# Denominator terms ahead of a one-hot batch, and their product behind the sixth pair of edge sums

## The chip, the core and the metric

The kernel runs on one core of a Trainium2 chip. The metric is the device time of one execution in microseconds (us). Five engines work side by side and wait for each other on semaphores: TensorE (PE in the profile; its weight loads are PEld), VectorE (DVE), ScalarE (ACT), GpSimd (POOL) and SyncE (SP).

## What is computed

A graph layer over 3125 nodes of 256 features and 50000 edges sorted by target, a mixing layer of eight heads, and a mixture of sixteen experts. The layers' normalisation is left out here:

```
xn  = layernorm(x)
gnn: msgs = mlp(xn[dst]); agg = segment_sum(msgs, src, 3125); out = mlp(xn + agg)
mix: q, k, v of xn; qn = normalize(q) * scale * temperature; kn = normalize(k) * scale
     kv_mod = einsum('bhni,bhnj,bhne->bhije', kn, kn, [1, v] / N)
     kv     = einsum('bhnd,bhne->bhde', kn, [1, v] / N)
     y = 0.5 * einsum(qn, qn, kv_mod) + scale**2 * einsum(qn, kv) + scale**4 * sum([1, v] / N)
     out = (y[1:] / y[0]) @ Wproj.T + bproj
x   = x + gnn + mix
x   = x + layernorm(x + moe(layernorm(x)))      # top 2 of 16 experts
```

The first component of `y` is the denominator, by which the others are divided.

## The kernel before

The nodes lie as 125 rows by 25 tiles. After a first pass (messages, queries, keys, values, and a sort of the edges into 416 slots of 128 edges, each of one target tile) comes the stretch that the change touches: the sums of the messages over edges and the query side of the mixing layer, interleaved by hand on every engine.

The query side goes through 13 chunks `u` of two tiles, each as two halves `g` of four heads, so 26 halves; the first chunk and the last two are written out, the others are a loop on each engine. The edges go along at 16 slots, or two batches of eight, per half. Per half the engines do this:

- GpSimd issues one indirect gather per slot into one of 16 buffers (L711), and waits for the edge sum that frees it (L710).
- VectorE makes a batch's one-hot matrices, 128 x 1024 elements, from an iota and the edges' places (`hot_batch`, L1237). In a half, the batch for the first four pairs of the next half goes into buffer 0 and that for the last four pairs into buffer 1.
- PE multiplies one-hot matrices with gathered messages, three products per slot (`agg_pair`, L1791): eight pairs of slots per half, `edges(0)` to `edges(7)`, into four PSUM places. A pair waits until the add of the pair two before it is done (L1786).
- VectorE adds each pair to the node rows (`add_pair`, L1255), `adding(0)` to `adding(7)`, each waiting for the pair's sums.
- Between them run the steps of the mixing layer. PE selects query pairs (L1844), ScalarE squares them (L940), PE multiplies the squares with the key sums (`y_pairs`, L1852), four rounds `c` per half. For the half that comes next PE transposes queries (L1803, L1813), ScalarE copies them (L931, L922), PE makes the linear part (`gram_of`, L1821), VectorE multiplies it by the query (`den_terms_of`, L1307, from PSUM), PE sums that over a head and adds a constant (`den_of`, L1826 and L1827), and VectorE takes the reciprocal (`den_rcp_of`, L1312), for which `y_terms` (L1832) waits at the start of that half.

Each engine runs its instructions in the order written. On PE a half is: per round `c`, the selection of the next round, `edges(2c)`, `y_terms` (in round 0), `y_pairs`, `gram_of` (round 1) or `den_of` (round 2), `edges(2c+1)`, and then the query transposes (rounds 0 and 1) or, in every second half, the projection (L1864, round 3). On VectorE it is the eight adds with the other steps between them. `q_rows` (L1288) writes rows that ScalarE splits (L909, L914).

Of the kernel before, what the change touches and what calls it, by code (L numbers as in the profile page):

```python
# [28 lines left out]
CHUNKS = T // 2 + 1  # L29
# [199 lines left out]
def program(nc, x, src, dst, gnn_w1, gnn_b1, gnn_w2, gnn_b2, Wqkv, bqkv, Wproj, bproj, temperature,  # L229
            gate_w, gate_b, ffn_w1, ffn_b1, ffn_w2, ffn_b2, gamma, beta, out):  # L230
    ctx = ExitStack()
    with ctx:
# [53 lines left out]
        c = Region(const.tensor, edges_at, edges_at + 3 * NQ)  # L286
# [211 lines left out]
        def at(t, tiles):  # L498

            return isinstance(t, int) and t in tiles  # L500
# [556 lines left out]
        def _(dve):  # L1057
# [82 lines left out]
            half = (SLOT - 1) / 2.0  # L1140
# [93 lines left out]
            def hot_batch(n, turn):  # L1234


                dve.tensor_tensor(hot_src[:, turn, :, :], iota_r.unsqueeze(1).broadcast_to([128, GB, 128]),  # L1237
                                  edge_loc[:, bass.ds(n * GB, GB)].unsqueeze(2).broadcast_to([128, GB, 128]),
                                  ALU.is_equal).then_inc(s.hot_src_ok, 1)

            def buckets(word):
                words = nc.values_load_multi_w_load_instructions(
                    bucket_words[:, bass.ds(word, 4)], engines=[mybir.EngineType.DVE], min_val=0, max_val=2 ** 20 - 1,
                    skip_runtime_bounds_check_because="four buckets of five bits each")[1]
                return [nc.s_assert_within((w // 32 ** k) % 32, 0, NB - 1, skip_runtime_bounds_check_because="clamped to the last bucket when packed")
                        for w in words for k in range(4)]

            def add_pair(m, half, bucket):

                dve.wait_ge(s.agg_mm, m + 2)  # L1250
                for j in range(2):
                    if not at(m + j, (0,)):
                        dve.wait_ge(s.agg_add, m + j)
                    rows = node[:, bass.ds(bucket[j], 1), :].rearrange("p a c -> p (a c)")
                    dve.tensor_tensor(rows, rows, agg_ps[2 * half + j][0:P, :], ALU.add).then_inc(s.agg_add, 1)  # L1255
# [29 lines left out]
            def q_rows(u, j):  # L1285
                if not at(u, (0,)):
                    dve.wait_ge(s.qnT_mm, u * 2)
                dve.tensor_tensor(  # L1288
                    q_row[:, j, :].rearrange("p (h d) -> p h d", h=H),
                    qkv[:, bass.ds(u * 2 + j, 1), 0:D].rearrange("p a (h d) -> p (a h) d", h=H),  # L1290
                    norm[:, bass.ds(u * 2 + j, 1), 0:H].rearrange("p a h -> p (a h)").unsqueeze(2).broadcast_to([P, H, DH]),
                    ALU.mult).then_inc(s.q_row_ok, 1)
# [7 lines left out]
            def q_lows(u, j):  # L1300
                dve.wait_ge(s.q_mid_ok, u * 2 + j + 1)
                dve.tensor_tensor(q_parts[:, j, :, 2 * DH:3 * DH], q_rest[:, j, :].rearrange("p (h d) -> p h d", h=H),
                                  q_parts[:, j, :, DH:2 * DH], ALU.subtract).then_inc(s.split_ok, 1)
# [6 lines left out]
            def den_rcp_of(u, g, tiles):  # L1310
                dve.wait_ge(s.den_mm, u * 2 + g + 1)
                dve.reciprocal(den_rcp[:, g, 0:P * tiles], bank[g][:, CH:CH + P * tiles]).then_inc(s.den_rcp_ok, 1)  # L1312

            def mix_of(u, g, tiles):
                half = u * 2 + g
                dve.wait_ge(s.y_mm, half * 4 + 4)
                dve.wait_ge(s.den_rcp_ok, half + 1)
                if not at(u, (0,)):
                    dve.wait_ge(s.proj_mm, u)
                dve.scalar_tensor_tensor(mixT[:, g, 0:P * tiles], bank[g][:, 0:P * tiles], v_total[:, g:g + 1],  # L1320
                                         den_rcp[:, g, 0:P * tiles], ALU.add, ALU.mult).then_inc(s.mix_ok, 1)
# [9 lines left out]
            def add_bias(u, tiles):  # L1331
                rows = x_sb[:, bass.ds(u * 2, tiles), :]
                dve.tensor_tensor(rows, rows, bsum_bc.unsqueeze(1).broadcast_to([P, tiles, D]), ALU.add).then_inc(s.bias_ok, 1)

            def add_mix(u, tiles):
                dve.wait_ge(s.proj_mm, u + 1)
                rows = x_sb[:, bass.ds(u * 2, tiles), :]
                dve.wait_ge(s.bias_ok, u + 1)
                dve.tensor_tensor(rows, rows, bview(6, 2, D, P)[:, 0:tiles, :], ALU.add).then_inc(s.x_ok, 1)

            def q_half(u, g, tiles, ahead):
                half = u * 2 + g
                nu, ng = (u, 1) if g == 0 else (u + 1, 0)
                ntiles = tiles if g == 0 else ahead
                adds = not (at(u, (CHUNKS - 1,)) and g == 1)
                m = half * 2 * GB + 2 * GB
                bucket = buckets(half * 4 + 4) if adds else None

                def adding(k):
                    if adds:  # L1350
                        add_pair(m + 2 * k, k % 2, bucket[2 * k:2 * k + 2])

                if g and not at(u, (0,)):
                    add_mix(u - 1, 2)
                adding(0)
                if g:
                    mix_of(u, 0, tiles)
                elif at(u, (CHUNKS - 1,)):
                    mix_of(u - 1, 1, 2)
                elif not at(u, (0,)):  # L1360
                    mix_of(u - 1, 1, 2)
                adding(1)
                if g:
                    for j in range(ahead):
                        q_lows(u + 1, j)
                adding(2)
                if g == 0:
                    add_bias(u, tiles)
                if g == 0 and ahead:
                    q_rows(u + 1, 0)  # L1370
                adding(3)
                if adds and not (at(u, (CHUNKS - 1,)) and g == 0):
                    hot_batch(half * 2 + 4, 0)
                if ntiles:
                    den_terms_of(nu, ng, ntiles)
                adding(4)
                if g == 0 and ahead == 2:
                    q_rows(u + 1, 1)
                adding(5)
                if g == 0 and ahead:  # L1380
                    for j in range(ahead):
                        q_rests(u + 1, j)
                adding(6)
                if ntiles:
                    den_rcp_of(nu, ng, ntiles)
                adding(7)
                if adds and not (at(u, (CHUNKS - 1,)) and g == 0):
                    hot_batch(half * 2 + 5, 1)
# [251 lines left out]
        def _(pe):  # L1640
# [175 lines left out]
            def gram_of(u, g, tiles):  # L1816
                half = u * 2 + g
                pe.wait_ge(s.q_ld_ok, half + 1)
                if not at(u, (0,)):
                    pe.wait_ge(s.mix_ok, half - 1)  # L1820
                mm(bank[g][:, CH:CH + P * tiles], gram[:, g, :], q_lin[:, g, 0:P * tiles], start=True, stop=True).then_inc(s.gram_mm, 1)  # L1821
# [45 lines left out]
            def q_half(u, g, tiles, ahead):  # L1867
                half = u * 2 + g
                nu, ng = (u, 1) if g == 0 else (u + 1, 0)
                ntiles = tiles if g == 0 else ahead  # L1870
                sums = not (at(u, (CHUNKS - 1,)) and g == 1)

                def edges(k):
                    if sums:
                        agg_pair(half * 2 + 2 + k // 4, k // 4, k % 4, half + 2)

                for c in range(4):
                    if c < 3:
                        sel_of(u, g, c + 1, tiles)
                    elif ntiles:  # L1880
                        sel_of(nu, ng, 0, ntiles)
                    edges(2 * c)
                    if c == 0:
                        y_terms(u, g, tiles)
                    y_pairs(u, g, c, tiles)
                    if c == 1 and ntiles:
                        gram_of(nu, ng, ntiles)
                    if c == 2 and ntiles:
                        den_of(nu, ng, ntiles)
                    edges(2 * c + 1)  # L1890
                    if c == 0 and ntiles:
                        q_rows_T(nu, ng, ntiles)
                    if c == 1 and ntiles:
                        q_parts_T(nu, ng, ntiles)
                    if c == 3 and g == 0 and not at(u, (0,)):
                        project(u - 1, 2)
# [200 lines left out]
```

## Time and profile before

| what | value |
|---|---|
| median of 3 runs | 1527.55 us (1527.49 to 1528.53) |
| the profiled execution | 1531.13 us, of which its span 1529.2 us |
| PE busy | 1116.7 us, 73% |
| VectorE busy | 946.5 us, 62% |
| GpSimd busy | 953.6 us, 62% |
| ScalarE busy | 477.5 us, 31% |
| granted PE clock, mean over the span | 0.871 of 2.4 GHz |

The span is the time from the first to the last record on the core. A group of the profile joins all instructions of a source line, engine and shape, gives their busy time and mean, and the idle time of the engine just ahead of them with what ended it. The end of a PE record is modelled; starts are recorded. The name "remote" stands for a release whose source the profile doesn't know, and "issue" for time in which the engine waited for nothing that the profile shows.

### The profile page before, as it was taken

The numbers are of one execution on the slowest core, as the hardware profiler recorded it, in microseconds if no ns is written. First come the engines' busy times: TensorE is split into PE (matmuls) and PEld (weight loads), VectorE is DVE, ScalarE is ACT, GpSimd is POOL, SyncE is SP. The second block draws the span as 40 slices with busy tenths as digits, with TensorE's granted clock in tenths as the row PEclk, the third lists the DMA queues.
The fourth block names the chain that finished last, engine by engine and source line by source line (L and its number), as shares of the span: only waits on it lengthen the run. The fifth ranks groups of instructions, "written<-read, shape, count | busy, mean of one in ns | idle before, by whom it ended". The sixth has DMA issues, their size and how long they took to land.

```text
span 1529.2 us, 25432 instructions
## 1 busy us (share of the span) xinstructions
PE 1116.7 (73%) x7084; PEld 764.2 (50%) x7085; DVE 946.5 (62%) x2221; ACT 477.5 (31%) x1280; POOL 953.6 (62%) x1043
## 2 busy tenths in 40 slices
PE   3888878888856676767677677776893599999900
PEld 2655543333323444434344344444783499999900
DVE  4998989999964545555455555554356534333366
ACT  1455324555512223222222222222331023322312
POOL 4598339999976666666666666674001368755426
PEclk8999988999987978888888878888995699999955
DMA  5001000000034444444444455454462222222292
GB/s 156 26 26 36 21 19 4 0 0 0 0 90 127 135 135 125 128 133 131 132 130 128 133 155 158 132 161 95 155 200 89 85 70 69 72 71 69 62 242 97
DMA packets 57121, 145.13 MB, mean 95 GB/s; under 512 B 11117, under 2 KB 24909, under 8 KB 56944
## 3 DMA queue, kind: packets, MB, share of 16 engines
q0 software_dynamic: 33488, 101.80, 23.0%
q1 hardware_dynamic: 23584, 42.74, 9.5%
q8 instruction: 23, 0.38, 0.1%
q14 instruction: 26, 0.21, 0.0%
HBM read 124.91 MB, written 19.59 MB: 94 GB/s over the span
## 4 chain that ended last, share of the span: by engine, by line
PE 45%; DVE 19%; another core or an unknown queue 12%; issue 9%; POOL 4%; DMA 4%; ACT 3%; DVEq 3%; SPq 1%; ACTq 0%; POOLq 0%
PE bank L2043 8%; PE bank L1791 7%; PE bank L2054 7%; DVE big L1182 4%; DVE node_buf L1255 3%; PE bank L1736 3%; POOL big L639 2%; DVE big L1181 2%; PE bank L1844 2%; PE bank L1664 2%; PE bank L1852 2%; PE bank L1957 2%; PE bank L1752 2%; DMA x_buf<-x 1%
## 5 line engine op out<-in xcount | busy, mean ns | idle before, releaser
L711 POOL DMA_INDIRECT big<-msg_rows,const x416 | 428.4, 1030 | 196.0 <-issue 95.2
L1255 DVE TENSOR_TENSOR node_buf<-node_buf,bank 125x256 f32 x416 | 174.4, 419 | 284.7 <-PE bank L1791 123.7
L1791 PE MATMUL bank<-big 128*128 128x256 bf16 x1248 | 210.4, 315 | 48.7 <-DVE node_buf L1255 36.9
L1182 DVE TENSOR_SCALAR big<-bank,big 125x416 bf16<-125x416 f16 x400 | 221.1, 669 | 0.8 <-PE bank L1664 0.8
L1791 PEld LDWEIGHTS bank<-big 128*128 128x128 bf16 x1248 | 127.8, 111 | 122.5 <-DVE node_buf L1255 53.9
L696 POOL TENSOR_TENSOR big<-big 125x512 f32<-125x512 f32 x150 | 170.4, 1174 | 5.0 <-POOL big L691 2.6
L940 ACT ACTIVATE big<-bank 128x500 f32<-128x500 f32 (+1 forms) x208 | 110.0, 572 | 202.1 <-remote 116.8
L1181 DVE TENSOR_SCALAR big<-bank,big 125x128 f16<-125x128 f16 x304 | 148.9, 501 | 5.9 <-PE bank L1664 5.9
L1034 ACT ACTIVATE mid<-bank,const 128x128 f32<-128x128 f32 x256 | 73.0, 368 | 209.6 <-PE bank L2043 199.1
L1664 PE MATMUL bank<-big 125*128 125x416 bf16 x400 | 105.4, 349 | 29.9 <-DVE big L1182 20.0
L2054 PE MATMUL bank<-big,mid 128*128 x512 | 121.0, 380 | 0.0
L745 POOL DMA_INDIRECT moe_rows<-mid,const x64 | 71.7, 1121 | 76.7 <-DVE mid L1571 73.1
L2054 PEld LDWEIGHTS bank<-big,mid 128*128 128x128 f32 x512 | 92.3, 190 | 10.1 <-issue 0.2
L1664 PEld LDWEIGHTS bank<-big 125*128 125x128 f16 x400 | 37.1, 98 | 104.0 <-DVE big L1182 62.7
L1844 PE MATMUL bank<-big,const 96*128 96x250 bf16 (+1 forms) x416 | 72.2, 304 | 22.0 <-ACT big L940 15.3
L1571 DVE TENSOR_TENSOR mid<-bank,node_buf 128x256 f32<-128x256 f32 x64 | 27.2, 425 | 91.3 <-PE bank L2054 75.8
L736 POOL DMA_INDIRECT mid<-xn_rows,const x64 | 63.0, 985 | 30.1 <-issue 12.2
L1852 PE MATMUL bank<-big 128*32 128x250 f32 (+1 forms) x832 | 79.0, 424 | 3.6 <-issue 3.0
L922 ACT ACTIVATE big<-bank 96x1000 bf16<-96x1000 bf16 (+1 forms) x26 | 25.1, 967 | 177.4 <-remote 169.4
L1694 PE MATMUL bank<-mid,big 128*125 128x384 f32 x200 | 80.4, 528 | 0.0
L1826 PE MATMUL bank<-big 128*128 128x250 f32 (+1 forms) x52 | 23.1, 534 | 66.8 <-DVE big L1307 45.2
L639 POOL TENSOR_TENSOR big<-big 125x256 f32<-125x256 f32 (+1 forms) x100 | 63.2, 632 | 6.1 <-ACT big L777 0.2
(306 smaller groups left out, 2144.5 us busy)
## 6 DMA issues: line engine op xcount, KB each, us to landing
big<-L_ffn_w SPq DMA_DIRECT2D x32, 512.0 KB
big<-msg_rows,const POOLq DMA_INDIRECT x416
big<-moe_rows SPq DMA_DIRECT2D x10, 560.0 KB
msg_rows<-big SPq DMA_DIRECT2D x25, 187.5 KB
xn_rows<-mid POOLq DMA_DIRECT2D x5, 625.0 KB, 6.0
x_buf<-x SPq DMA_DIRECT2D x5, 560.0 KB
big<-xn_rows SPq DMA_DIRECT2D x5, 560.0 KB
out<-big SPq DMA_DIRECT2D x5, 560.0 KB
```

Of the source, the lines that this page charges most:

```text
L696: pool.tensor_tensor(pairs[:, h, :].rearrange("p (d i) -> p d i", i=DH), k[:, h, 0:DH].unsqueeze(1).broadcast_to([P, 16, DH]), windows(k[: ...
L711: pool.indirect_dma_start(msgs[n % (2 * GB)], None, msg_rows, bass.IndirectOffsetOnAxis(edge_idx[:, n:n + 1], 0)).then_inc(msgs_in[n % (2 ...
L940: act.activation(q_pairs[:, c % 2, 2 * b:2 * b + 2, 0:P * tiles], bview(2 + b, 2, P * tiles), ACT.Square).then_inc(s.q_pairs_ok, 1)
L1181: dve.tensor_scalar(hot_d, iota_ps[0:P, 0:128], col(slot_r), col(val_dst), ALU.is_equal, ALU.mult)
L1182: dve.tensor_scalar(hot_q, iota_ps[0:P, :], col(slot_q), col(pow_loc), ALU.is_equal, ALU.mult).then_inc(s.col_hot_ok, 1)
L1255: dve.tensor_tensor(rows, rows, agg_ps[2 * half + j][0:P, :], ALU.add).then_inc(s.agg_add, 1)
L1664: mm(sort_ps, hot_d, hot_q, skip_group_check=True, **group).then_inc(s.col_mm, 1)
L1791: last = mm(agg_ps[k % 4], hot_src[:, turn, k, :], msgs[slot][:, D * i:D * i + D], start=i == 0, stop=i == 2, skip_group_check=True)
L1844: last = mm(bview(2 + b, 2, w)[:, h % 2, :], sel[0:96, c, :], qT[:, g, w * h:w * h + w], start=True, stop=True, skip_group_check=True)
L1852: last = mm(bank[g][32 * h:32 * h + 32, 0:P * tiles], kv[:, g, c, 32 * h:32 * h + 32], q_pairs[:, c % 2, h, 0:P * tiles], start=False, sto ...
L2043: last = mm(bview(2 + j % 2, 4, 128)[:, f, :], w1_turn[j % 2][:, FF * k + 128 * f:FF * k + 128 * f + 128], tokT[:, j % 2, k, :], start=k = ...
L2054: last = mm(bank[6 + j % 2][:, 0:D], hidT[:, j % 2, c, :], w[:, D * c:D * c + D], start=c == 0, stop=c == 3)
```

## The change

Two steps change places with their neighbours, in every half; nothing is added or taken out. On VectorE, in `q_half`, the step `den_terms_of` of the coming half goes ahead of the batch into buffer 0, and this batch now stands behind `adding(4)` instead of `adding(3)`. On PE, in `q_half`, `den_of` goes behind `edges(5)` instead of ahead of it. The written-out start ahead of the first chunk is unchanged, and the last chunk has no such batch.

```diff
                 adding(3)
-                if adds and not (at(u, (CHUNKS - 1,)) and g == 0):
-                    hot_batch(half * 2 + 4, 0)
                 if ntiles:
                     den_terms_of(nu, ng, ntiles)
                 adding(4)
+                if adds and not (at(u, (CHUNKS - 1,)) and g == 0):
+                    hot_batch(half * 2 + 4, 0)
                 if g == 0 and ahead == 2:
                     q_rows(u + 1, 1)
                 adding(5)
@@
                     y_pairs(u, g, c, tiles)
                     if c == 1 and ntiles:
                         gram_of(nu, ng, ntiles)
+                    edges(2 * c + 1)
                     if c == 2 and ntiles:
                         den_of(nu, ng, ntiles)
-                    edges(2 * c + 1)
                     if c == 0 and ntiles:
                         q_rows_T(nu, ng, ntiles)
```

## Rows read from the trace of the kernel before

**Rows 1.** Windows: busy us (count) of each engine, granted clock, DMA share.

```profile
core 0: us, PE busy (x) PEld busy (x) DVE busy (x) ACT busy (x) POOL busy (x), PEclk, DMA share, GB/s
...
434.00:1084.00 650.00, 457.84 (x3142) 280.10 (x3143) 338.23 (x669) 166.13 (x342) 428.73 (x417) 0.83 0.46 133
```

**Rows 2.** Groups by line, 434 to 1084 us: busy, mean ns, idle before.

```profile
L711 POOL DMA_INDIRECT big<-msg_rows,const x416 | 428.4, 1030 | 196.0 <-issue 95.2 <-PE bank L1791 58.2 <-remote 42.5
...
L1255 DVE TENSOR_TENSOR node_buf<-node_buf,bank 125x256 f32 x416 | 174.4, 419 | 284.7 <-PE bank L1791 123.7 <-remote 104.7 <-DVE node_buf L1255 33.0
...
L1826 PE MATMUL bank<-big 128*128 128x250 f32 (+1 forms) x52 | 23.1, 534 | 66.8 <-DVE big L1307 45.2 <-issue 21.6
```

**Rows 3.** Timeline of one half, g = 0: start, us, engine, line, idle before.

```profile
821.02 0.82 PE L1791 MATMUL bank<-big 128*128 128x256 bf16 x6
...
824.51 0.42 DVE L1255 TENSOR_TENSOR node_buf<-node_buf,bank 125x256 f32 x1 [1.66 <-PE bank L1791]
...
825.14 0.42 DVE L1255 TENSOR_TENSOR node_buf<-node_buf,bank 125x256 f32 x1 [0.21 <-DVE node_buf L1255]
825.48 1.22 DVE L1237 TENSOR_TENSOR big<-const 128x1024 bf16<-128x1024 f16 x1
826.14 1.38 POOL L711 DMA_INDIRECT big<-msg_rows,const  x1 [0.30 <-issue]
826.62 0.47 DVE L1307 SCALAR_TENSOR_TENSOR big<-bank,big 128x250 f32<-128x250 f32 x1
...
827.15 1.20 PE L1826 MATMUL bank<-big 128*128 128x250 f32 x2 [3.22 <-DVE big L1307]
...
828.60 1.46 PE L1791 MATMUL bank<-big 128*128 128x256 bf16 x6
...
830.32 0.42 DVE L1255 TENSOR_TENSOR node_buf<-node_buf,bank 125x256 f32 x1 [3.23 <-PE bank L1791]
...
830.99 0.42 DVE L1255 TENSOR_TENSOR node_buf<-node_buf,bank 125x256 f32 x1 [0.25 <-issue]
...
831.33 0.42 DVE L1288 TENSOR_TENSOR big<-big 125x256 f32 x1
...
831.74 0.42 DVE L1255 TENSOR_TENSOR node_buf<-node_buf,bank 125x256 f32 x1
...
831.93 1.49 PE L1791 MATMUL bank<-big 128*128 128x256 bf16 x6
832.37 0.42 DVE L1255 TENSOR_TENSOR node_buf<-node_buf,bank 125x256 f32 x1 [0.21 <-DVE node_buf L1255]
...
834.35 1.46 PE L1791 MATMUL bank<-big 128*128 128x256 bf16 x6
...
837.30 1.72 DVE L1312 RECIPROCAL big<-bank 128x250 f32<-128x250 f32 x1
...
839.09 0.67 PE L1832 MATMUL bank<-big 128*128 128x250 f32 x2
```

**Rows 4.** The same timeline, the half before it (g = 1).

```profile
803.80 0.42 DVE L1255 TENSOR_TENSOR node_buf<-node_buf,bank 125x256 f32 x1 [0.21 <-issue]
...
805.28 0.47 DVE L1307 SCALAR_TENSOR_TENSOR big<-bank,big 128x250 f32<-128x250 f32 x1
805.66 0.41 DVE L1255 TENSOR_TENSOR node_buf<-node_buf,bank 125x256 f32 x1
...
805.80 0.82 PE L1826 MATMUL bank<-big 128*128 128x250 f32 x2 [3.73 <-DVE big L1307]
...
806.88 1.46 PE L1791 MATMUL bank<-big 128*128 128x256 bf16 x6
```

**Rows 5.** All gathers of line 711: duration in ns (min/median/max), first and last start.

```profile
L711 POOL DMA_INDIRECT big<-msg_rows,const x416: 940/946/1927, 433.9 to 1056.4; - x139
```

**Rows 6.** Windows of 4 us behind the wait of `den_of`, columns as in group 1.

```profile
758.00:762.00 4.00, 3.44 (x32) 2.08 (x30) 1.57 (x4) 2.06 (x4) 3.09 (x4) 1.00 0.45 135
...
829.00:833.00 4.00, 2.93 (x14) 1.78 (x13) 2.01 (x5) 2.86 (x6) 2.06 (x3) 0.50 0.35 104
```

**Rows 7.** Timeline, the wait of `den_of` in an earlier half.

```profile
756.77 0.69 PE L1826 MATMUL bank<-big 128*128 128x250 f32 x2 [0.80 <-DVE big L1307]
```

## The prediction

> **What bounds the kernel now.** I read the windows by stage first: the change lies only in the stretch from 434 to 1084 us, where the edge sums and the query passes run together. There no engine is full: PE is busy for 457.84 of 650 us, DVE for 338.23, POOL for 428.73 [rows 1]. So the stretch is bound by waits between engines, and I read next which groups stand idle. POOL's gathers take 428.4 us busy, 95.2 us of issue gaps, and some 101 us of waits for edge sums that free their buffers (the rest of the 196.0) [rows 2]: gathers have slack. On PE the largest idle of any line is that of L1826, the first product of `den_of`: 66.8 us, 45.2 of it put down to L1307, `den_terms_of` on DVE [rows 2].
>
> Third, the timeline of one half, to see what ends that wait. `adding(3)` ends at 825.14 + 0.42 = 825.56; the one-hot batch follows at 825.48 (its start overlaps the add's end), `den_terms_of` at 826.62 ends at 827.09, and PE starts L1826 at 827.15 after 3.22 us of idleness [rows 3]. The batch alone puts 826.62 - 825.48 = 1.14 us between an add that PE needs and a term that PE needs. All 24 halves that have a batch here show this order; another is 803.80, 805.28, 805.80 [rows 4].
>
> **The change part by part.** *The terms ahead of the batch.* `den_terms_of` starts 1.14 us sooner, right behind `adding(3)`. Its input `gram_of` stands ahead of the fourth pair of edge sums in PE's order, so it is there whenever `adding(3)` could run.
>
> *`den_of` behind edges(5).* PE now meets edges(5) first, which waits for `adding(3)` alone. A consumer on PE starts 827.15 - 827.09 = 0.06 us after its releaser [rows 3], so PE resumes at 825.62 and not at 827.15: 1.53 us sooner (1.52 in the other half [rows 4]). `den_of` then finds its terms done. The sum of edges(5), `den_of` and the selection ahead of edges(6) is what it was. The product `den_of` took 828.60 - 827.15 = 1.45 us and edges(5) 1.46 [rows 3], so its end moves from 828.60 to 825.62 + 1.46 + 1.45 = 828.53: no later, and the reciprocal that reads it starts only at 837.30, behind `adding(6)` [rows 3]. Cost nothing; without that cover it would cost one edges(5), 1.46 us. The upper end is 24 x 1.53 = 36.7 us.
>
> *The batch behind `adding(4)`.* DVE's queue behind it holds `q_rows(u+1, 1)` (in g = 0) and `adding(5)`; edges(7) on PE waits for `adding(5)`, and ScalarE's split waits for the rows. No edge sum needs the batch itself before the next half. There are two kinds of halves. In 10 of 24 the adds of `adding(4)` start right behind the terms (805.66 [rows 4]) and would do so again; the pair takes 830.99 + 0.42 - 830.32 = 1.09 us [rows 3], the batch 1.14 behind it, so that `adding(5)` is free some 2.7 us behind `adding(3)`, at about 806.9. That is where edges(5), whose sums it adds, only began before (806.88 [rows 4]). PE's 1.53 us carry on. In the other 14 `adding(4)` is late: 830.32, after 3.23 us of idleness [rows 3]. Here it matters whether its sums are released by PE's going on:
> - If they are, `adding(4)` shifts to 828.79 and ends at 829.88, the batch ends at 831.02, the rows (0.41 pitch: 831.33 to 831.74 in the trace) at 831.43, and `adding(5)` at 832.5, against 832.37 + 0.42 = 832.79 before. PE reaches edges(7) at 834.35 - 1.53 = 832.82 and doesn't wait: 1.53 us kept.
> - If they aren't, `adding(4)` ends at 831.41 as before, the batch at 832.55, the rows at 832.96, `adding(5)` at 834.0, and edges(7) starts at 834.06 for 834.35: 0.29 us kept [rows 3].
>
> So the lower end is 10 x 1.53 + 14 x 0.29 = 19.4 us, the upper 36.7.
>
> *What is late next.* After the half, `y_terms` (L1832) starts at 839.09, 0.07 us behind the reciprocal (837.30 + 1.72), and this holds in 20 of 24 halves [rows 3]. The next late thing is thus `adding(6)` and the reciprocal: they move with edges(6), but DVE has the batch in that chain now. I take 24 us, two thirds of the upper end and nearer the lower, because of this.
>
> *The batch against the gathers.* A gather's issue takes 0.946 us at the median and 1.927 at most; that which began at 826.14 under a batch took 1.38, and the mean of 1030 ns over 416 gives 35 us of stretch in all [rows 2, 3, 5]. Moving 24 batches can spare or add at most 24 x (1.927 - 0.946) = 23.5 us of it. I take nothing: the count of batches is the same, and POOL has 101 us of waits to swallow it. The Trainium skill says, in SBUF — State Buffer, Who interferes with whom, that a VectorE instruction with two SBUF inputs blocks a GpSimd instruction that reads SBUF; the one-hot compare has two such inputs. The trace agrees as far as the stretched gathers stand beside batches. By the rule alone the sum could lose up to the 23.5 us named, by the rows of waits it loses none.
>
> **The rivals.**
> *Nothing moves (0.15).* Edges(3) end by their record at 821.02 + 0.82 = 821.84, but their add starts at 824.51, with DVE idle for 1.66 us before it [rows 3]. Something holds a finished sum for up to 2.7 us, and no row names it. If that hold and not PE's wait sets the pace, PE resumes 1.53 us sooner and meets a hold as much longer at `adding(6)`. For it: DVE's adds sit idle for 284.7 us, most for sums [rows 2]. Against: ScalarE and the late adds move only after PE goes on. Time: 1524 to 1530.
>
> *The batch binds (slower, 0.13).* The batch now lies in the chain `adding(4)`, batch, `adding(5)`, `adding(6)`, reciprocal, `y_terms`. It decides once `adding(5)` ends later than PE's arrival at edges(7), a slack of 834.35 - 832.79 = 1.56 us today [rows 3], which PE's gain itself would use up. If PE's gain is lost in waiting and the 14 late halves pay the batch in full, 14 x 1.14 = 16 us come on top: 1543. Against it: edges(6) and its add don't wait for the batch.
>
> *The clock stays up (0.10).* Behind the idle 3.22 us of that half the granted clock was 0.50, the lower of the two levels (1.2 GHz), from 829 to 833 us, one of eight such windows; behind a wait of 0.80 us (756.77) it was 1.00 [rows 6, 7]. A pair of edge sums took 1.46, 1.49 and 1.46 us there, against 0.82 at 821.02 [rows 3]: 3 x 0.65 = 2 us per half. With waits 1.53 us shorter, eight halves could keep the upper level: 16 us on top of 36.7, 1475. The Trainium skill says the same of an idle PE in TensorE: Matmul & The Clock Gate, Part 1: its clock falls back to half when it has been idle. The two windows agree with that.
>
> **How the numbers follow.** The sum is made within the profiled execution (span 1529.2 us, 1531.13 with what lies around it); the median of the runs shown, 1527.55, is 3.6 us lower, and I take the 24 us from the median: 1503.5. Forecast (0.62): 1491 (36.7 kept) to 1508 (19.4 kept). Range 1484 to 1529: it goes down into the clock's case by some 7 us and up through "nothing moves"; out of it stay most of the slower case and the far end of the clock's. Some 0.2% (3 us) is about what a measurement of this kernel can tell from no change. Faster: 0.62 + 0.10 and none of the rest, less 0.02 for a gain that shrinks below 3 us: 0.70. Same: the first rival and that 0.02, 0.16; slower 0.14, with 0.01 of the first.
>
> **What would show it.** In the trace of the changed kernel the idle time ahead of L1826 should fall from 66.8 us to nearly nothing, and that ahead of L1791 rise from the wait that is left, by some 30 us (66.8 - 36.7): right for the first step. `den_terms_of` should start within 0.1 us of the end of `adding(3)`, and edges(5) 0.06 us behind that end. The pitch of two halves (reciprocal to reciprocal) should fall by some 2 us; if it doesn't while L1826 no longer waits, the hold sets the pace. If edges(7) waits for `adding(5)` in most halves, the batch binds. The prediction is wrong in its size if PE's clock over the stretch changes by more than a few hundredths, or if POOL's waits (101 us) vanish.

## The result and the profile after

The changed kernel takes 1525.49 us (median of 35 runs) against 1527.63 us (35 runs of the kernel before): a ratio of 0.9982, 95% interval 0.9977 to 0.9987. It is some 2 to 3 us faster, in the place of the forecast 24 us. So 1503.5 us was wrong, and 1525.49 us lies in the range only because that was drawn up through the rival "nothing moves" (1524 to 1530 us), which is what came.

The groups by line of the changed kernel, 434 to 1084 us, answer to [rows 2]; the window under them to [rows 1]:

```profile
L711 POOL DMA_INDIRECT big<-msg_rows,const x416 | 422.7, 1016 | 200.7 <-issue 98.1 <-PE bank L1791 54.2 <-remote 48.5
L1791 PE MATMUL bank<-big 128*128 128x256 bf16 x1248 | 209.6, 314 | 91.6 <-DVE node_buf L1255 66.0 <-issue 24.9
L1255 DVE TENSOR_TENSOR node_buf<-node_buf,bank 125x256 f32 x416 | 174.0, 418 | 292.9 <-remote 158.7 <-PE bank L1791 75.6 <-DVE node_buf L1255 32.2
...
L1826 PE MATMUL bank<-big 128*128 128x250 f32 (+1 forms) x52 | 17.0, 411 | 0.3 <-DVE big L1307 0.3
```

```profile
434.00:1084.00 650.00, 461.53 (x3153) 283.03 (x3154) 338.06 (x672) 168.47 (x345) 423.82 (x420) 0.83 0.47 133
```

In the kernel before, the row of the edge sums was this:

```profile
L1791 PE MATMUL bank<-big 128*128 128x256 bf16 x1248 | 210.4, 315 | 48.7 <-DVE node_buf L1255 36.9 <-issue 10.5
```

PE's wait ahead of L1826 is gone: 66.8 us have become 0.3. But L1791 waits 91.6 us in place of 48.7, VectorE's adds (L1255) wait 292.9 us where it was 284.7, and the clock is 0.83 as before. The time went into other waits of the same loop.

The timeline of a half with g = 0, against [rows 3]:

```profile
821.73 0.42 DVE L1255 TENSOR_TENSOR node_buf<-node_buf,bank 125x256 f32 x1 [4.62 <-remote]
...
825.80 0.82 PE L1791 MATMUL bank<-big 128*128 128x256 bf16 x6
...
826.97 0.42 DVE L1255 TENSOR_TENSOR node_buf<-node_buf,bank 125x256 f32 x1 [0.21 <-DVE node_buf L1255]
...
827.30 0.47 DVE L1307 SCALAR_TENSOR_TENSOR big<-bank,big 128x250 f32<-128x250 f32 x1
...
827.45 0.83 PE L1791 MATMUL bank<-big 128*128 128x256 bf16 x6 [0.27 <-DVE node_buf L1255]
828.11 0.59 PE L1826 MATMUL bank<-big 128*128 128x250 f32 x2
...
828.38 0.95 POOL L711 DMA_INDIRECT big<-msg_rows,const  x1 [0.30 <-issue]
...
830.78 0.42 DVE L1255 TENSOR_TENSOR node_buf<-node_buf,bank 125x256 f32 x1 [3.00 <-remote]
830.80 0.95 POOL L711 DMA_INDIRECT big<-msg_rows,const  x1 [1.47 <-remote]
...
831.80 1.22 DVE L1237 TENSOR_TENSOR big<-const 128x1024 bf16<-128x1024 f16 x1
...
833.90 0.42 DVE L1255 TENSOR_TENSOR node_buf<-node_buf,bank 125x256 f32 x1 [0.21 <-issue]
...
834.38 1.40 PE L1791 MATMUL bank<-big 128*128 128x256 bf16 x6 [0.15 <-DVE node_buf L1255]
...
835.92 1.72 DVE L1312 RECIPROCAL big<-bank 128x250 f32<-128x250 f32 x1
```

The steps stand as the change wrote them: `adding(3)` ends at 826.97 + 0.42 = 827.39, edges(5) start 0.06 us later, `den_of` right behind. From that end to the reciprocal it is 8.53 us, against 837.30 - 825.56 = 11.74 before [rows 3]. So this half does gain 3.2 us there, and it doesn't keep them: an earlier add of it now waits 4.62 us. Two more things are to be seen. Edges(4) end at 825.80 + 0.82 = 826.62 by their record, and their add starts 4.16 us later. And it starts at the moment (830.78) at which GpSimd goes on (830.80) after a wait for such a sum. Whatever lets the finished sum out lets both go on. GpSimd's last gather had ended by its record at 828.38 + 0.95 = 829.33, so the sum came out 1.45 us behind that.

The half of [rows 3] shows the same in the kernel before:

```profile
822.55 0.82 PE L1791 MATMUL bank<-big 128*128 128x256 bf16 x6
...
830.34 0.94 POOL L711 DMA_INDIRECT big<-msg_rows,const  x1 [1.57 <-PE bank L1791]
```

There edges(4) end by their record at 822.55 + 0.82 = 823.37. PE goes on at 827.15, and the add of these sums starts only at 830.32 [rows 3]: 6.95 us behind their end, and with GpSimd.

All 416 gathers of the changed kernel:

```profile
L711 POOL DMA_INDIRECT big<-msg_rows,const x416: 943/949/1929, 435.0 to 1057.3; - x139
```

From the first to the last it is 622.3 us; it was 622.5 [rows 5]. That is 1.50 us per gather, in both.

### The profile page after: what moved, and what is told of

Read it like the earlier page. It is cut to its first block, busy times and chain, and to the rows that moved or that the text cites. A ratio compares the mean times of both kernels' runs of the same rounds, so it can differ in the third digit from the quotient of the medians.

```text
span 1526.3 us, 25432 instructions
## 1 busy us (share of the span) xinstructions
PE 1121.2 (73%) x7084; PEld 768.0 (50%) x7085; DVE 945.7 (62%) x2221; ACT 479.8 (31%) x1280; POOL 950.0 (62%) x1043
## 4 chain that ended last, share of the span: by engine, by line
PE 39%; DVE 17%; POOL 13%; issue 11%; another core or an unknown queue 10%; DMA 3%; ACT 3%; DVEq 2%; SPq 1%; POOLq 0%; ACTq 0%
PE bank L1791 8%; POOL big L696 8%; PE bank L2043 8%; PE bank L2054 7%; DVE node_buf L1255 3%; DVE big L1182 3%; POOL big L639 2%; PE bank L1852 2%; DVE big L1181 2%; PE bank L1844 2%; PE bank L1957 2%; DMA x_buf<-x 1%; PE bank L1864 1%; DVEq L1255 1%
## 5 line engine op out<-in xcount | busy, mean ns | idle before, releaser
L711 POOL DMA_INDIRECT big<-msg_rows,const x416 | 422.7, 1016 | 200.7 <-issue 98.1
L1255 DVE TENSOR_TENSOR node_buf<-node_buf,bank 125x256 f32 x416 | 174.0, 418 | 292.9 <-remote 158.7
L1791 PE MATMUL bank<-big 128*128 128x256 bf16 x1248 | 209.6, 314 | 91.6 <-DVE node_buf L1255 66.0
L1182 DVE TENSOR_SCALAR big<-bank,big 125x416 bf16<-125x416 f16 x400 | 227.6, 692 | 0.9 <-PE bank L1664 0.9
L1791 PEld LDWEIGHTS bank<-big 128*128 128x128 bf16 x1248 | 126.8, 111 | 179.1 <-DVE node_buf L1255 104.0
L1181 DVE TENSOR_SCALAR big<-bank,big 125x128 f16<-125x128 f16 x304 | 157.2, 529 | 5.1 <-PE bank L1664 5.1
L1664 PEld LDWEIGHTS bank<-big 125*128 125x128 f16 x400 | 37.1, 98 | 106.9 <-DVE big L1182 66.8
L1852 PE MATMUL bank<-big 128*32 128x250 f32 (+1 forms) x832 | 85.5, 440 | 6.4 <-issue 5.4
L1844 PEld LDWEIGHTS bank<-big,const 96*128 96x128 bf16 x416 | 40.6, 109 | 48.5 <-ACT big L940 20.7
L2043 PEld LDWEIGHTS bank<-mid 128*128 128x128 f32 x512 | 63.8, 196 | 1.6
```

The source lines that it names most:

```text
L711: pool.indirect_dma_start(msgs[n % (2 * GB)], None, msg_rows, bass.IndirectOffsetOnAxis(edge_idx[:, n:n + 1], 0)).then_inc(msgs_in[n % (2 ...
L1181: dve.tensor_scalar(hot_d, iota_ps[0:P, 0:128], col(slot_r), col(val_dst), ALU.is_equal, ALU.mult)
L1182: dve.tensor_scalar(hot_q, iota_ps[0:P, :], col(slot_q), col(pow_loc), ALU.is_equal, ALU.mult).then_inc(s.col_hot_ok, 1)
L1664: mm(sort_ps, hot_d, hot_q, skip_group_check=True, **group).then_inc(s.col_mm, 1)
L1791: last = mm(agg_ps[k % 4], hot_src[:, turn, k, :], msgs[slot][:, D * i:D * i + D], start=i == 0, stop=i == 2, skip_group_check=True)
L1844: last = mm(bview(2 + b, 2, w)[:, h % 2, :], sel[0:96, c, :], qT[:, g, w * h:w * h + w], start=True, stop=True, skip_group_check=True)
```

## The experiments

Each ratio is against the kernel before on the same chip. Theory O: the order of PE's and VectorE's steps sets the pace (my forecast). Theory H: finished sums of PE are held while GpSimd issues gathers, and that sets it. Theory B: PE runs out of gathered buffers. Line numbers shift by up to ten where lines were added.

**Without the gathers.** After the first 16 gathers no more are issued, in the changed kernel and in the one before; the sums use the 16 buffers again and again, so the output lacks fresh messages.

```diff
-            for n in range(NQ):
+            for n in range(2 * GB):
@@
-                    pe.wait_ge(msgs_in[slot], rounds * 16)
+                    pe.wait_ge(msgs_in[slot], 16)
```

> The changed kernel, with only the first 16 gathers issued; the 400 others are left out, and every later edge sum takes the messages that lie in its buffer, so GpSimd is idle from about 455 us on. Theory H (something that goes with the gathers holds finished edge sums, and that hold sets the pace of a half): the idle time ahead of the adds of line 1255 falls well under 292.9 us, a half falls from 24 us to 18 to 20 us, and the time is 1390 to 1450 us. Theory O (the order of PE and VectorE by itself sets the pace, the gathers are hidden): within 10 us of 1525. Theory B (GpSimd's rate of issue over 16 buffers sets the pace, without any hold): faster as well, but the lag between the modelled end of a pair of edge sums and its add, some 2.7 us in the kernel before, stays where VectorE is idle.

> The kernel before, with only the first 16 gathers issued, as in the run beside it. Theory H: with the hold gone the wait of the product for its terms sets the pace again, so this one is slower than the changed kernel without gathers by the gain that was forecast, 19 to 37 us. Theory O: the same distance as with gathers, 2 to 3 us. Theory B: between the two, as the order matters only where GpSimd doesn't.

Measured: 1299.25 us (ratio 0.8544, 0.853 to 0.8558) with the change and 1325.77 us (0.8722, 0.8706 to 0.8738) without it. H's direction held, but its size was far short. Groups by line, 434 to 1084 us, of the kernel before with 16 gathers, then of the changed one:

```profile
L1255 DVE TENSOR_TENSOR node_buf<-node_buf,bank 125x256 f32 x416 | 173.2, 416 | 97.7 <-DVE node_buf L1255 60.4 <-PE bank L1791 30.6 <-remote 3.9
...
L1826 PE MATMUL bank<-big 128*128 128x250 f32 (+1 forms) x52 | 17.6, 420 | 31.9 <-DVE big L1307 31.9
```

```profile
L1255 DVE TENSOR_TENSOR node_buf<-node_buf,bank 125x256 f32 x416 | 173.1, 416 | 77.9 <-DVE node_buf L1255 59.9 <-PE bank L1791 12.4 <-remote 4.6
...
L1826 PE MATMUL bank<-big 128*128 128x250 f32 (+1 forms) x52 | 15.0, 370 | 0.8 <-DVE big L1307 0.8
```

Here the change brings 1325.77 - 1299.25 = 26.5 us, close to the 24 forecast, and does it by the forecast way: L1826 waits 31.9 us for the terms, then 0.8. So the argument on PE and VectorE was right as far as these two go. Some 220 us of the kernel go with the gathers, and they hide the gain. PE's granted clock is up too: 0.97 from 434 to 838 us in the changed kernel with 16 gathers, against 0.83 with all.

**What of a gather does it.** Three kernels: gathers of 64 bytes per edge; all gathers replaced by plain loads of 128 rows, issued from SyncE with the same waits; and the paced spare, where 400 gathers of 64 bytes go to memory that nobody reads, each behind the same wait as before and behind the transfer eight before it into the same place, while PE uses the first 16 buffers. In all three the messages are not the right ones.

```diff
+            narrow = msg_rows.rearrange("n (k c) -> (n k) c", c=32)
...
-                pool.indirect_dma_start(msgs[n % (2 * GB)], None, msg_rows,
+                w = 3 * D if n < 2 * GB else 32
+                pool.indirect_dma_start(msgs[n % (2 * GB)][:, 0:w], None, msg_rows if n < 2 * GB else narrow,
```

```diff
+                if n >= 2 * GB:
+                    sp.wait_ge(s.agg_mm, n - (2 * GB - 1))
+                sp.dma_start(msgs[n % (2 * GB)], msg_rows[128 * (n % 24):128 * (n % 24) + 128, :]).then_inc(msgs_in[n % (2 * GB)], 16)
```

```diff
+            spare = [big[:, phase - 512 + 16 * k:phase - 496 + 16 * k].bitcast(BF16) for k in range(8)]
+            for n in range(2 * GB, NQ):
+                k = n % 8
+                pool.wait_ge(s.agg_mm, n - (2 * GB - 1))
...
+                pool.indirect_dma_start(spare[k], None, narrow,
+                                        bass.IndirectOffsetOnAxis(edge_idx[:, n:n + 1], 0)).then_inc(msgs_in[8 + k], 16)
```

> The changed kernel with all 416 gathers issued, but those after the 16th fetch 64 bytes per edge in place of 1536, so that the sums take wrong messages. The issue on GpSimd stays, the bytes go. If the hold comes with the issue of the gathers (descriptors made by GpSimd): time within 15 us of 1525 and adds idle about as long. If it comes with the bytes that land: near the time without gathers.

> The changed kernel with all 416 gathers replaced by plain loads of 128 consecutive message rows from the SyncE queue, of the same bytes and under the same waits for free buffers; the sums take wrong messages. The bytes stay, the issue on GpSimd goes. If the hold comes with GpSimd's issue: near the time without gathers, 1390 to 1450 us. If it comes with the bytes: near 1525. Three experts' weights load later here, behind the sums, which may cost up to 10 us.

> The changed kernel, but after the first 16 gathers the other 400 fetch 64 bytes per edge into spare memory that nobody reads, each still waiting for the same edge sum as before; the edge sums go on using the first 16 buffers, so nobody on PE waits for a gather. It leaves out fresh messages from the 17th slot on. Theory H (GpSimd's issuing holds finished sums of PE back, whoever uses the gathers): the time stays at that of the narrow gathers, 1505 to 1525 us, and the idle time ahead of the adds (L1255) near 290 us. Theory B (PE runs out of gathered buffers): it falls to that of the kernel with 16 gathers, 1295 to 1305 us, idle time near 78 us.

Measured: 1515.08 us with 64 bytes, 1294.04 us with SyncE's loads (before: 1521.48), 1518.76 us with the paced spare gathers (before: 1519.68). Groups by line of the paced spare:

```profile
L718 POOL DMA_INDIRECT big<-msg_rows,const x400 | 404.5, 1011 | 191.2 <-issue 96.9 <-PE bank L1798 47.1 <-remote 46.8
...
L1262 DVE TENSOR_TENSOR node_buf<-node_buf,bank 125x256 f32 x416 | 173.9, 418 | 288.6 <-remote 139.5 <-PE bank L1798 85.9 <-DVE node_buf L1262 34.9
```

Neither the bytes nor the need of the messages matters: B falls. Gathers that nobody wants slow the sums as much as those that are wanted: the adds wait 288.6 us, and 292.9 with those. It is GpSimd's issuing of them.

**Gathers without a wait.** As the paced spare, but with one wait for the first sum in place of the 400; the wait for the spare place stays.

```diff
+            pool.wait_ge(s.agg_mm, 1)
             for n in range(2 * GB, NQ):
                 k = n % 8
-                pool.wait_ge(s.agg_mm, n - (2 * GB - 1))
```

> As the paced one, but the 400 spare gathers wait for no edge sum from the second on: GpSimd issues them back to back and is then done. It leaves out fresh messages from the 17th slot on. Theory H: 400 issues of 0.95 us with 0.30 us between them take some 500 us; while they run two halves take 48 us or more, and behind the last of them about 30 us, as with 16 gathers; the time is 1400 to 1480 us. Theory B: two halves take 30 us all through, 1295 to 1305 us. A third reading, that GpSimd's waiting on PE's semaphore and not its issuing holds the sums, gives 1295 to 1310 us here and 1505 to 1525 us in the paced kernel.

Measured: 1827.49 us. Windows of 100 us of this kernel, with the gathers and behind them, columns as in [rows 1], its timeline at 700 us, and the first and last start of the spare gathers:

```profile
600.00:700.00 100.00, 12.72 (x36) 4.76 (x36) 2.62 (x6) 1.82 (x4) 76.22 (x79) 0.50 0.08 7
...
1100.00:1200.00 100.00, 91.78 (x785) 61.09 (x783) 83.01 (x167) 41.51 (x86) 0.00 (x0) 1.00 0.00 0
```

```profile
699.04 1.09 POOL L718 DMA_INDIRECT big<-msg_rows,const  x1 [0.30 <-issue]
700.14 0.13 PEld L1859 LDWEIGHTS bank<-big 128*32 128x32 f32 x1 [2.67 <-issue]
700.44 1.09 POOL L718 DMA_INDIRECT big<-msg_rows,const  x1 [0.30 <-issue]
701.54 0.58 PE L1859 MATMUL bank<-big 128*32 128x250 f32 x1 [2.22 <-issue]
```

```profile
L718 POOL DMA_INDIRECT big<-msg_rows,const x400: 943/947/2090, 457.1 to 990.7; - x134
```

This is the hold laid bare, and far stronger than H had it. While gathers follow each other without a wait, at (990.7 - 457.1) / 399 = 1.34 us each, PE starts 36 matmuls in 100 us, against 785 behind them; at 700 us one PE instruction starts each time a gather ends (699.04 + 1.09 = 700.13, then 700.14). With the 400 waits the time is 1518.76 us, without them 1827.49: the waits for sums, which I had read as slack of GpSimd, are the pauses in which PE gets on. The third reading in the expectation, that the waiting does harm, falls.

**The two parts of the change, one at a time.** `terms_only` has VectorE's step alone, `product_only` PE's alone; each is the diff of the change cut to one of its engines.

> One part alone: the denominator terms go ahead of the one-hot batch on VectorE, and the product stays ahead of the sixth pair of edge sums on PE. If PE's wait set the pace, 24 halves would gain up to 1.14 us each, 27 us: 1493 to 1510 us. Theory H (the hold on PE's finished sums while gathers are issued sets it): within 0.3% of the kernel before, a ratio of 0.997 to 1.003.

> The other part alone: the product goes behind the sixth pair of edge sums on PE, and the batch stays ahead of the terms on VectorE. If PE's wait set the pace, PE would go on 1.53 us sooner in each half and meet the product's terms as they end (edges to 827.08, terms at 827.09), so up to 36 us: 1484 to 1505 us. Theory H: within 0.3% of the kernel before, a ratio of 0.997 to 1.003.

Measured: 1518.86 us, ratio 0.9989 (0.998 to 0.9999), and 1518.67 us, ratio 0.9984 (0.9974 to 0.9995). Both within 0.3%, as H had it; O falls again.

**Posts, ring, pause.** Four edits of the changed kernel that leave nothing out: one semaphore increment per pair of sums; each gather waiting for the sum eight slots back in place of sixteen; a fill of one column on GpSimd behind each gather; and a longer fill that is waited for. In every kernel with fills SyncE also waits for GpSimd's step behind the gathers before it loads weights into the memory that the fills write; with the small fill this costs little (a ratio of 1.0003).

```diff
-                    last.then_inc(s.agg_mm, 1)
+                last.then_inc(s.agg_mm, 2)
```

```diff
-                if n >= 2 * GB:
-                    pool.wait_ge(s.agg_mm, n - (2 * GB - 1))
+                if n >= 8:
+                    pool.wait_ge(s.agg_mm, n - 7)
```

```diff
+                if n >= 2 * GB:
+                    pool.memset(big[:, phase - 512 + n:phase - 511 + n], 0.0)
```

```diff
+                if n >= 2 * GB:
+                    alone(pool.memset(big[:, phase - 512:phase - 512 + 256], 0.0))
```

> The changed kernel with one semaphore increment of 2 behind each pair of edge sums in place of an increment of 1 behind each of the two; nothing is left out. If the hold is met anew at each increment that PE sends (theory H, per message): 208 fewer of them save 20 us or more, 1470 to 1505 us. If the hold is a stretch of time after which everything finished is released together (theory H, per time), the second increment of a pair was released with the first: 1517 to 1530 us, ratio to the kernel before 0.995 to 1.003.

> The changed kernel with each gather waiting for the edge sum eight slots back and not sixteen, so that GpSimd can run at most eight gathers on end; nothing is left out. Theory H, burst form (the hold lasts as long as gathers follow each other without a pause, and a burst ends when the free buffers are used up): bursts of half the length, holds shorter, 1440 to 1500 us. Theory B (PE lacks gathered buffers): half the buffers make it slower, over 1530 us.

> The changed kernel with one small fill of 128x1 on GpSimd behind each gather from the 17th on, some 0.1 to 0.3 us that issues no transfer; nothing is left out. Theory H, burst form: finished sums pass in the pauses between gathers, so that a longer pause shortens the hold: 1400 to 1500 us. Rival: the pause adds 400 times 0.1 to 0.3 us to a GpSimd that paces the stretch: 1530 to 1600 us. Third: the hold depends on the share of time with a gather only: within 0.5% of the changed kernel.

> The changed kernel with a fill of 128x256 on GpSimd behind each gather from the 17th on, waited for before the next gather, so that the pause between two gathers grows from 0.30 us to some 0.5 us or more; nothing is left out. Theory C: GpSimd's cycle grows by some 0.2 us per slot, up to 80 us, of which its waits can swallow a part: 1545 to 1600 us. Theory L, where pauses let finished sums through: GpSimd's waits go and the time falls or stays, 1440 to 1520 us.

Measured: 1517.22 us (0.9978, 0.9964 to 0.9993), 1520.26 us (0.9995, 0.9984 to 1.0005), 1520.74 us (1.0003, 0.9992 to 1.0014), 1551.21 us (before: 1526.95). The number of posts and the depth of the ring don't matter, so H falls in the forms that made the hold one per post or one per burst of gathers. The small fill says little: its 0.12 us lie inside the 0.30 us that were idle anyway, and the next gather starts no later. The longer one says much. Groups by line of it, 434 to 1134 us:

```profile
L712 POOL DMA_INDIRECT big<-msg_rows,const x416 | 402.3, 967 | 118.6 <-POOL big L715 79.1 <-issue 27.3 <-PE bank L1794 12.0
L1794 PE MATMUL bank<-big 128*128 128x256 bf16 x1248 | 233.1, 312 | 177.5 <-DMA big<-msg_rows,const 168.6 <-DVE node_buf L1258 6.7 <-issue 0.6
L1258 DVE TENSOR_TENSOR node_buf<-node_buf,bank 125x256 f32 x416 | 174.8, 420 | 297.0 <-PE bank L1794 238.3 <-DVE node_buf L1258 32.6 <-issue 17.9
L715 POOL MEMSET big<- 128x256 f32 x400 | 130.1, 325 | 0.3
```

With a pause of 0.33 + 0.27 = 0.60 us behind each gather GpSimd hardly waits for sums (12.0 us), the "remote" waits of the adds have shrunk from 158.7 to 7.8 us, and PE waits for gathers instead: 168.6 us. Now GpSimd binds in plain sight, at (402.3 + 118.6 + 130.1) / 416 = 1.56 us per gather, little more than the 1.50 with waits.

**Fewer gathers, and other work.** Theory L: each gather adds the same delay. Theory C: the stretch runs at GpSimd's cycle of issues and waits, 1.5 us per gather. From the 17th slot on, every second slot, or every fourth, uses the messages that lie in its buffer; and in a third kernel two fills of 128x512 stand in place of each gather. None of the three has all fresh messages.

```diff
+                if n >= 2 * GB and n % 2 == 1:
+                    continue
@@
-                    pe.wait_ge(msgs_in[slot], rounds * 16)
+                    pe.wait_ge(msgs_in[slot], 16 if k % 2 == 1 else rounds * 16)
```

```diff
+                for _ in range(2):
+                    alone(pool.memset(big[:, phase - 512:phase - 512 + 512], 0.0))
```

> The changed kernel, with a gather only for every second slot from the 17th on (216 of 416); the other slots use the messages that lie in their buffer, so fresh messages for these are left out. Theory L (each gather costs PE's finished sums the same delay): on the line between 1299 us (16 gathers) and 1515 us (all), 1390 to 1420 us. Theory C (GpSimd's own cycle of issues and waits, some 1.5 us per gather, is what the stretch runs at): 216 of 1.5 us are 325 us, less than the 400 us that the other engines need by themselves, so 1299 to 1340 us.

> As with half the gathers, but three of four from the 17th slot on are issued (316 of 416). Theory L: 1450 to 1475 us. Theory C: 316 of 1.5 us are 475 us in place of the 400 that the other engines need, so 1350 to 1390 us.

> The changed kernel with two fills of 128x512 on GpSimd (some 1.1 us of work, each waited for) in place of each gather from the 17th on, behind the same wait for an edge sum; fresh messages from the 17th slot on are left out. If any work on GpSimd at this duty holds PE's finished sums, 1480 us or more. If it is the issuing of indirect transfers that holds them: 1295 to 1330 us.

Measured: 1308.23, 1386.5 and 1334.59 us (before: 1526.95). First and last start of the gathers with three quarters of them:

```profile
L713 POOL DMA_INDIRECT big<-msg_rows,const x316: 940/946/1987, 433.9 to 918.6; - x158
```

A knee, as C had it: half of the gathers cost nearly nothing over 1299 us; 316 take 484.7 us, 1.53 us each; 416 take 622.3. PE's clock was 0.94 over the stretch of the 316 (434 to 918 us) and 0.83 over that of the 416, at nearly the same time per gather, so PE's clock isn't what sets it. The fills hold nothing: GpSimd is busy for 420.6 us with them, yet the edge sums start at 444.9 and 844.3 us at the first and last, as with 16 gathers (445.1 and 839.3). Their 35 us over 1299 us stand behind these sums, where GpSimd's last fill starts only at 921.4 us. So it is issuing indirect transfers, not being busy. Plain transfers issued by GpSimd were not tried: whether these would hold the sums too stays open.

**Versions that might beat both.** Two shorter pauses, by waited fills of 128x1 and of 128x128, as in the diff above with other widths; and a one-hot batch made by eight compares with one input each, so that no gather is stretched by a batch.

```diff
-                dve.tensor_tensor(hot_src[:, turn, :, :], iota_r.unsqueeze(1).broadcast_to([128, GB, 128]),
-                                  edge_loc[:, bass.ds(n * GB, GB)].unsqueeze(2).broadcast_to([128, GB, 128]),
-                                  ALU.is_equal).then_inc(s.hot_src_ok, 1)
+                for k in range(GB):
+                    last = dve.tensor_scalar(hot_src[:, turn, k, :], iota_r, edge_loc[:, bass.ds(n * GB + k, 1)], None, ALU.is_equal)
+                last.then_inc(s.hot_src_ok, 1)
```

> As the longer pause, with a fill of 128x1 (0.12 us) waited for behind each gather: with the 0.27 us from the end of a fill to the next gather the pause is about 0.39 us in place of 0.30 (0.60 in the run before); nothing is left out. If a pause of this size lets a finished sum through, GpSimd binds without waiting: 416 of 0.95 + 0.39 us are 557 us in place of the 650 of the stretch, 1425 to 1460 us. If it is too short, the hold stays and the waits with it: 1515 to 1560 us.

> The same with a fill of 128x128, some 0.2 us, so a pause of about 0.47 us between the two; nothing is left out. If it lets finished sums through: 416 of 1.42 us are 591 us, 1460 to 1495 us. If not: 1530 to 1580 us.

> The changed kernel with each one-hot batch made by eight compares of 128x128 against a scalar per partition, in place of one compare of 128x1024 with two inputs from SBUF; nothing is left out. 49 gathers of the kernel before lie under a batch and take up to 1.93 us in place of 0.95, some 33 us in all. Theory C (the stretch runs at GpSimd's cycle of issues and waits): if the eight compares stretch no gather, the mean gather falls to 0.95 to 0.97 us and the time by 15 to 35 us, to 1487 to 1508 us; if they stretch them as much, no change. Theory L (a hold per gather, whatever its length): 1515 to 1530 us in both cases.

Measured: 1531.36 us (1.0072, 1.0052 to 1.0092), 1529.49 us (1.0052, 1.0035 to 1.0069), 1529.02 us (1.0003, 0.9992 to 1.0015). None is better. GpSimd's row with eight compares, against 422.7 and 200.7 us in the changed kernel:

```profile
L711 POOL DMA_INDIRECT big<-msg_rows,const x416 | 399.5, 960 | 226.6 <-issue 96.6 <-PE bank L1791 74.8 <-remote 55.2
```

The gathers got 23 us shorter and the waits ahead of them 26 us longer. The pause of 0.49 us is 0.19 us longer than the 0.30 before, 399 x 0.19 = 76 us in all, and cost some 8 us against the kernel before (1529.49 - 1521.04). So C in its simple form falls too: the number of gathers sets the stretch, and their length and the pause (up to 0.49 us) hardly do. The 1.50 us are no floor of the issuing either, as without waits the gathers follow at 1.34 us, and PE then all but stands. What in the chip makes that 1.5 us per gather, of which the trace shows 0.95 as work, stays open.

## Why the prediction was wrong

- *What bounds the kernel now.* The step that failed is the reading "gathers have slack", from some 101 us of waits. They are no slack. With fewer gathers the time falls, along a knee; with other orders of the sums it stays. The gathers set the pace of this stretch at 1.50 us each, and 416 of these are the 622 us. PE's idle 66.8 us ahead of L1826 were a place at which PE waited for that pace, not the cause of it.
- *The terms ahead of the batch, `den_of` behind edges(5).* Right, as the trace after shows (0.06 us, 0.3 us), and worth 26.5 us once the gathers are away. This is 1.1 us for each of 24 halves, between the forecast ends of 0.8 (19.4 / 24) and 1.53.
- *The batch behind `adding(4)`.* I asked whether held sums are let out by PE's going on, and put 19.4 us at the lower end if not. Both ends assumed that what PE gains in a half it keeps. It doesn't: of the half above 3.2 us were gained behind `adding(3)`, and a 4.62 us wait stood ahead of it. The lower end had to be nothing. The sums weren't let out by PE's going on either: in the half of [rows 3] the add came 3.17 us behind that (830.32 - 827.15).
- *What is late next.* Not the reciprocal: `y_terms` (L1832) waits 1.2 us for it in the whole stretch, and waited 7.2 us before. The next finished sum is late, at any place of the half.
- *The batch against the gathers.* Taken as nothing, and so it is, for another reason: even 23 us less of stretch brought nothing. The rule cited from the Trainium skill (SBUF — State Buffer, Who interferes with whom) agrees as far as eight compares with one SBUF input shortened the longest gather from 1.93 to 1.47 us. Each of them is shorter too (274 ns for 1222), and the run doesn't tell the two apart.
- *Nothing moves (0.15).* This came, in time and in its words: a hold sets the pace, and PE meets as much of it later. What it lacked was the hold's owner, and its size: "up to 2.7 us" was 6.95 us for the next pair of the same half. The "against" that I set beside it (late adds move only after PE goes on) misread the order for a cause: the add went on when GpSimd did (830.32 and 830.34). A span of 622 us for 416 gathers, with VectorE and PE both idle behind finished work, deserved more than 0.15.
- *The batch binds (0.13).* Its sign came, its time did not. Edges(7) now start 0.06 us behind the end of `adding(5)` in 21 of 24 halves (4 before), after 0.15 us of waiting in the half above and 13.5 us in the 21 together, so the slack of 1.56 us was used up. But this isn't what took the gain. In `product_only`, where the batch keeps its old place, edges(7) wait so in 7 of 24 halves, and the kernel is no faster. With 16 gathers they wait so in all 24, 7.2 us together, and the change does gain 26.5 us.
- *The clock stays up (0.10).* Not here (0.83 in both); it does so without gathers (0.97 from 434 to 838 us), where L1791 takes 275 ns in place of 314. How much of the 220 us is the hold and how much the clock that rises with its end, no run separates.
- *What would show it.* L1826 fell to 0.3 us; L1791 rose by 42.9 us, not 30. The pitch of two halves (reciprocal to reciprocal) was 48.26 us (789.04 to 837.30) and is 47.30 (788.62 to 835.92), but the pair before it was 46.47 and is 48.10. From the first reciprocal to the last it was 594.4 us (476.1 to 1070.5) and is 591.4 (478.5 to 1069.9): 0.24 us less for two halves, not 2. "If it doesn't while L1826 no longer waits, the hold sets the pace" was the right test.

## What to carry to other kernels

An engine that shows waits is not thereby out of the race: where its partner's finished work is seen late, its waits are part of the pace. Divide the stretch by the count of what repeats in it (here 622 us by 416 gathers) and take that thing away in a trial before reordering anything else. And where a finished result starts its reader microseconds late, look for what the third engine does at the moment when it is let go.

## What the runs showed of the hardware

- While GpSimd issues indirect transfers, sums that PE has finished by its record reach VectorE late: 4.16 us in the half above, and 6.95 us in that of [rows 3]. The ends of PE's records are modelled, so whether PE ends late or its end is told late isn't shown. With gathers that wait for no sum PE itself comes to 36 matmuls in 100 us. Fills on GpSimd, busy for 420.6 us, and plain loads from SyncE (1294.04 us with all 416) don't do that.
- The moment of release differs. At 700 us of the kernel without waits PE goes on as a gather ends (700.44 + 1.09 = 701.53, then 701.54). In the half above the sum came out 1.45 us behind the end of the last gather's record.
- The Trainium skill says, in SBUF — State Buffer, Who interferes with whom, that PE waits on no one. That is said of SBUF's ports. Taken for PE as a whole it doesn't hold here: PE, waiting for nothing that the profile shows (2.22 us `issue`), did stand behind GpSimd's issuing, and the measurement decides. By which path was not tried.
- A pause of 0.60 us behind each gather lets nearly every sum through at once ("remote" waits of 7.8 us in all), one of 0.39 or 0.49 us doesn't. With these pauses a slot costs 1.52 to 1.56 us, without them 1.50.
